# Listing the expert units in two passes, and loading the first six before the last rows are scattered

**Profile.** The page is one execution under the profiler, slowest core; times in us unless marked ns, Lnnn a source line. Parts: engine busy times, 40 slices in busy tenths (PEclk is TensorE's granted clock), DMA queues, the critical chain, the costliest instruction groups (busy, mean ns, idle before and its releaser), DMA issues.

```text
span 752.7 us, 15794 instructions
## 1 busy us (share of the span) xinstructions
PE 523.5 (70%) x4441; PEld 376.2 (50%) x4442; DVE 551.8 (73%) x1219; ACT 425.5 (57%) x781; POOL 379.0 (50%) x374
## 2 busy tenths in 40 slices
PE   1376725564469949999993577764699689999940
PEld 0132225563224327788882466653244367888830
DVE  4987677888679818788882478875978377888835
ACT  1289988993446516566660468744455276666610
POOL 4032103233777744778875112246777426668760
PEclk9999969887689979999997689977699899999985
DMA  9600000000111313443432310000113134343319
GB/s 282 178 0 0 1 0 1 0 1 15 43 46 54 96 49 70 84 92 88 91 75 84 123 56 2 1 23 32 48 50 103 47 69 88 85 88 88 79 51 330
DMA packets 95049, 51.10 MB, mean 68 GB/s; under 512 B 76026, under 2 KB 84180, under 8 KB 94996
## 3 DMA queue, kind: packets, MB, share of 16 engines
q1 hardware_dynamic: 85908, 31.67, 17.3%
q0 software_dynamic: 9088, 18.76, 7.9%
HBM read 16.27 MB, written 23.90 MB: 53 GB/s over the span
## 4 chain that ended last, share of the span: by engine, by line
PE 36%; DVE 18%; POOL 14%; issue 14%; ACT 7%; DMA 6%; SPq 4%; POOLq 0%; DVEq 0%; ACTq 0%
POOL routed_rows L660 12%; PE PC L1218 6%; PE PC L1016 4%; PE PC L1220 4%; PE PC L1219 4%; PE PA L1202 3%; PE PA L1203 2%; PE PA L1204 2%; DMA big<-routed_rows 2%; DVE BN L1238 2%; SPq L526 2%; DMA RR<-expert_results 2%; PE PA L995 1%; DVE big L1443 1%; PE PB L1202 1%
## 5 line engine op out<-in xcount | busy, mean ns | idle before, releaser
L716 POOL DMA_INDIRECT expert_results<-RR,DG x156 | 176.2, 1130 | 96.3 <-DVE RR L1795 54.1
L660 POOL DMA_INDIRECT routed_rows<-big,SLQ x128 | 137.3, 1073 | 55.7 <-issue 44.8
L951 ACT ACTIVATE SC<-PA,B1T,scl 128x256 f32<-128x256 f32 x208 | 100.5, 564 | 77.3 <-PE PA L1204 77.3
L1218 PE MATMUL PC<-W2H,big 128*128 x624 | 118.4, 222 | 5.1 <-issue 3.0
L1219 PE MATMUL PC<-W2H,big 128*128 x624 | 116.7, 219 | 0.0
L1220 PE MATMUL PC<-W2L,big 128*128 x624 | 116.6, 219 | 0.0
L1786 DVE SCALAR_TENSOR_TENSOR big<-SC,scl,big 128x1024 f16<-128x1024 f32 x78 | 100.2, 1284 | 2.8
L1218 PEld LDWEIGHTS PC<-W2H,big 128*128 128x128 f16 x624 | 60.5, 97 | 26.8 <-issue 17.5
L1202 PE MATMUL PA<-big,W1H 128*128 128x256 f16 x208 | 59.1, 284 | 18.7 <-DMA big<-routed_rows 17.2
L1016 PE MATMUL PC<-QW,big 128*128 128x128 f32 x256 | 41.1, 336 | 42.6 <-DVE big L1443 27.9
L607 POOL TENSOR_TENSOR RS<-VA,halfneg 128x4 f32<-128x4 f32 x24 | 28.0, 1168 | 82.0 <-DVE VA L1477 81.9
(11 more groups left out here) (271 smaller groups left out, 1254.8 us busy)
## 6 DMA issues: line engine op xcount, KB each, us to landing
RR<-expert_results SPq DMA_DIRECT2D x16, 512.0 KB, 4.3
routed_rows<-pad_zeros SPq DMA_DIRECT2D x23, 128.0 KB
expert_results<-RR,DG POOLq DMA_INDIRECT x156
X<-n_L_attn_a_hidden_states SPq DMA_DIRECT2D x2, 1024.0 KB, 6.8
big<-in_L_ffn_w SPq DMA_DIRECT2D x1, 2048.0 KB, 8.9
routed_rows<-big,SLQ POOLq DMA_INDIRECT x128, 2.4
out_x<-X SPq DMA_DIRECT2D x8, 256.0 KB, 5.4
big<-routed_rows SPq DMA_TRANSPOSE x78
```

The source lines that it names most:

```text
L660: pool.indirect_dma_start(routed, bass.IndirectOffsetOnAxis(ap=SLQ[:, slot, t, c:c + 1], axis=0), XHL[:, slot, t, c, :].bitcast(I32), None ...
L716: pool.indirect_dma_start(results, bass.IndirectOffsetOnAxis(ap=DG[:, k, r, 0:1], axis=0), YT[:, k, r, :], None).then_inc(result_stored[k] ...
L951: ins = act.activation(HF[:, k % 3, b * RU:(b + 1) * RU], up_out(k, b), ACT.Gelu, scale=INV1, bias=B1T[:, bass.ds(b1_at + b, 1)])
L1218: pe.matmul(o, hh, W2H[:, at], start=(b == 0), stop=False)
```

**Old kernel.**

- time, median of 3: 753.15 us (751.16 to 757.9)
- the profiled execution, its own time: 754.43 us
- its span: 752.7 us
- TensorE matmul busy: 523.5 us (70%)
- VectorE busy: 551.8 us (73%)
- ScalarE busy: 425.5 us (57%)
- GpSimd busy: 379.0 us (50%)
- scatters of rows (GpSimd, 128): 137.3 us, 1073 ns each
- scatters of results (GpSimd, 156): 176.2 us, 1130 ns each

**Reference program.**

```python
x = x + attn_a(layernorm(x))     # angular kernel attention, 512 keys
x = x + ffn(layernorm(x))        # layer 0
x = x + attn_b(layernorm(x))     # linear attention
x = x + ffn(layernorm(x))        # layer 1

def ffn(x):                      # 8 experts, the best 2 for each token, and a shared one
    top_w, top_i = jax.lax.top_k(x @ gate_w + gate_b, 2)
    gw = jax.nn.softmax(top_w)
    combine = (gw[:, :, None] * one_hot(top_i, 8)).sum(axis=1)
    for e in range(8):
        out += combine[:, e:e+1] * (gelu(x @ w1[e] + b1[e]) @ w2[e] + b2[e])
    return out + gelu(x @ ws1 + bs1) @ ws2 + bs2
```

**Change tried.** The table now lists 16 runs of units instead of 8: first, for each expert, the whole units that the rows of the first half fill (at least 9 in all, as an assertion says), then, for each expert, the units that are left. The counts of the first half are kept by routing for that. The loads of the first six units wait for the scatters of the first half's four groups; behind the sixth load SyncE waits for all pads and all scatters. The working array of the table doubles, and lies in a part of `big`.

```diff
+    FULL_UNITS = -(-(TOK - E * (RU - 1)) // RU)
+    assert FULL_UNITS >= RING
...
+        UM = carve([2 * E, TABLE])
...
-                sp.wait_ge(s["pads_stored"], 32 * (E * (layer + 1) + SPARE))
                 for k in range(4):
-                    sp.wait_ge(scattered[k], 16 * 2 * TPG * (NG // 4) * (layer + 1))
+                    sp.wait_ge(scattered[k], 16 * 2 * TPG * (NG // 4 * layer + 1))
+
+                def all_rows_stored():
+                    sp.wait_ge(s["pads_stored"], 32 * (E * (layer + 1) + SPARE))
+                    for k in range(4):
+                        sp.wait_ge(scattered[k], 16 * 2 * TPG * (NG // 4) * (layer + 1))
...
+                    if isinstance(u, int) and u == RING - 1:
+                        all_rows_stored()
...
+                    if half == 0:
+                        dve.tensor_tensor(CN[0:1, 0, :], PADF[0:1], region_of[0:1], ALU.subtract)
...
-                    step(dve.tensor_tensor(CN[one], PADF[one], region_of[one], ALU.subtract))
-                    step(dve.tensor_scalar(CNI[one], CN[one], float(RU - 1), None, ALU.add))
+                    step(dve.scalar_tensor_tensor(CN[one, 1, :], PADF[one], float(RU - 1), region_of[one], ALU.add,
+                                                  ALU.subtract))
+                    step(dve.tensor_copy(CNI[one], CN[one]))
+                    step(dve.tensor_scalar(NTI[one], CNI[one], RU.bit_length() - 1, None, ALU.logical_shift_right))
+                    step(dve.tensor_copy(NTF[one], NTI[one]))
+                    whole, most = NTF[one, 0, :], NTF[one, 1, :]
...
+                    step(dve.tensor_copy(LEN[one, 0, :], whole),
+                         dve.tensor_tensor(LEN[one, 1, :], most, whole, ALU.subtract))
...
+                    step(dve.scalar_tensor_tensor(after, whole, float(RU), after, ALU.mult, ALU.add))
...
-                    step(dve.tensor_tensor(begun, unit_no[one].unsqueeze(1).to_broadcast([1, E, TABLE]),
-                                           CUM[one].unsqueeze(2).to_broadcast([1, E, TABLE]), ALU.is_ge))
+                    step(dve.tensor_tensor(begun, unit_no[one].unsqueeze(1).to_broadcast([1, 2 * E, TABLE]),
+                                           CUM[one].unsqueeze(2).to_broadcast([1, 2 * E, TABLE]), ALU.is_ge))
                     step(dve.tensor_reduce(UE[one], by_unit, AX.X, ALU.add))
-                    step(dve.tensor_tensor(begun, begun, JUMP[one].unsqueeze(2).to_broadcast([1, E, TABLE]),
+                    step(dve.scalar_tensor_tensor(UE[one], UM[one, E - 1, :], float(-E), UE[one], ALU.mult, ALU.add))
+                    step(dve.tensor_tensor(begun, begun, JUMP[one].unsqueeze(2).to_broadcast([1, 2 * E, TABLE]),
                                            ALU.mult))
                     step(dve.tensor_reduce(UR[one], by_unit, AX.X, ALU.add))
```

More of the change, by code:

```diff
@@ L262, in build @@
         YS = carve([2, GT])
+        carved[0] += 2 * GT
+        UM = carve([2 * E, TABLE])
+        assert carved[0] <= YS_AT + (E + 8) * RS_TILES * ROW // 2
         carved[0] = YS_AT + (E + 8) * RS_TILES * ROW // 2
@@ L282, in build @@
         D1 = sb("D1", [P, E, HT])
-        CN, CNI, NTI = sb("CN", [P, E]), sb("CNI", [P, E], I32), sb("NTI", [P, E], I32)
+        CN, CNI, NTI = sb("CN", [P, 2, E]), sb("CNI", [P, 2, E], I32), sb("NTI", [P, 2, E], I32)
         PADF, PADI = sb("PADF", [P, E]), sb("PADI", [P, E], I32)
-        NTF, CUM, JUMP = sb("NTF", [P, E]), sb("CUM", [P, E]), sb("JUMP", [P, E])
-        UE, UR, UM = sb("UE", [P, TABLE]), sb("UR", [P, TABLE]), sb("UM", [P, E, TABLE])
+        NTF, CUM, JUMP = sb("NTF", [P, 2, E]), sb("CUM", [P, 2 * E]), sb("JUMP", [P, 2 * E])
+        LEN, jump_base = sb("LEN", [P, 2, E]), sb("jump_base", [P, 2 * E])
+        UE, UR = sb("UE", [P, TABLE]), sb("UR", [P, TABLE])
         URI = sb("URI", [P, TABLE], I32)
@@ L428, in build @@
         GATE_STEPS = 5
-        CONSTS, SCALE_STEPS, TABLE_STEPS, SMALL = 31, 10, 14, 10
+        CONSTS, SCALE_STEPS, TABLE_STEPS, SMALL = 33, 10, 17, 10
         def roots(norm):
@@ L586, in _ @@
             const(pool.tensor_scalar(down_e[:, 0, :], iota_e[:, 0, :], -1.0, float(E), ALU.mult, ALU.add))
+            const(pool.memset(jump_base[:], float(REGION)))
+            const(pool.memset(jump_base[:, E - 1:E], float(REGION - E * REGION)))
             const(pool.memset(chain_on[:], 1.0))
@@ L1709, in table, with step @@
                     n = [layer * TABLE_STEPS]
-                    def step(ins):
+                    def step(*several):
                         n[0] += 1
-                        ins.then_inc(s["table_step"], 1)
+                        several[-1].then_inc(s["table_step"], 1)
                         dve.wait_ge(s["table_step"], n[0])
                     one = slice(0, 1)
-                    step(dve.tensor_tensor(CN[one], PADF[one], region_of[one], ALU.subtract))
-                    step(dve.tensor_scalar(CNI[one], CN[one], float(RU - 1), None, ALU.add))
+                    step(dve.scalar_tensor_tensor(CN[one, 1, :], PADF[one], float(RU - 1), region_of[one], ALU.add,
[4 more added lines that the diff above has]
+                    whole, most = NTF[one, 0, :], NTF[one, 1, :]
                     if layer:
@@ L1724, in table @@
                     step(dve.tensor_copy(PADI[one], PADF[one]))
[L1725 to L1728, removed]
+                    step(dve.tensor_copy(LEN[one, 0, :], whole),
+                         dve.tensor_tensor(LEN[one, 1, :], most, whole, ALU.subtract))
+                    step(dve.tensor_tensor_scan(CUM[one], onesf[one, 0:2 * E], LEN[one].rearrange("p a e -> p (a e)"),
+                                                0.0, ALU.mult, ALU.add))
+                    step(dve.scalar_tensor_tensor(JUMP[one], NTF[one].rearrange("p a e -> p (a e)"), float(-RU),
+                                                  jump_base[one], ALU.mult, ALU.add))
+                    after = JUMP[one, E - 1:2 * E - 1]
+                    step(dve.scalar_tensor_tensor(after, whole, float(RU), after, ALU.mult, ALU.add))
                     begun, by_unit = UM[one], UM[one].rearrange("p e u -> p u e")
-                    step(dve.tensor_tensor(begun, unit_no[one].unsqueeze(1).to_broadcast([1, E, TABLE]),
-                                           CUM[one].unsqueeze(2).to_broadcast([1, E, TABLE]), ALU.is_ge))
+                    step(dve.tensor_tensor(begun, unit_no[one].unsqueeze(1).to_broadcast([1, 2 * E, TABLE]),
+                                           CUM[one].unsqueeze(2).to_broadcast([1, 2 * E, TABLE]), ALU.is_ge))
                     step(dve.tensor_reduce(UE[one], by_unit, AX.X, ALU.add))
-                    step(dve.tensor_tensor(begun, begun, JUMP[one].unsqueeze(2).to_broadcast([1, E, TABLE]),
+                    step(dve.scalar_tensor_tensor(UE[one], UM[one, E - 1, :], float(-E), UE[one], ALU.mult, ALU.add))
+                    step(dve.tensor_tensor(begun, begun, JUMP[one].unsqueeze(2).to_broadcast([1, 2 * E, TABLE]),
                                            ALU.mult))
```

**After the run.** Run time went down by 1.5%.

| | before | after |
|---|---|---|
| time, median of 4 runs each | 755.26 us (751.16 to 757.9) | 744.8 us (737.64 to 747.37) |
| ratio | | 0.9851, 95% interval 0.9807 to 0.9896 |
| span of the profiled execution | 752.7 us | 745.1 us |

A forecast was written before the change was run, and what follows sets the result against it. The prediction took the wait for all scatters to set the start of the routed work, whose own pace TensorE sets. From 753 us it took off 19 us and added 6 us for the table: 740 us, range 732 to 749 us.

The forecast's parts named there:

- 19 us won: At both layers' hand-over to the routed experts: about 10 and 6 us of idle time, plus 1.5 us each for the clock.
- The wait that goes: TensorE's idle time before the routed work, set by the wait for all scatters: about 10 us in layer 0, 6 us in layer 1.
- When the loads start: First six loads, waiting only for table and pads, can be issued at about 250 us and land before the shared work ends.
- The routed stage's own pace does not change: Routed stage of each layer: its pace, set by TensorE, and its number of units were to stay the same.
- 1.5 us in each layer for the clock: Start of the routed work: a TensorE clock that does not fall at the hand-over gives back an estimated 1.5 us each time.
- The table's price of 6 us: Table-making in the shared stage: longer reductions and products, three added steps, 2.5 to 3 us per layer, charged in full.
- The strongest way to be slower: Table delays the shared stage 3 us in both layers, and units after the sixth still await the last scatter: 759 us.

**Why the prediction was right, and which of its terms were not.**

The prediction was 740 us (732 to 749), from 19 us won and 6 us paid; the kernel took 744.8 us, ratio 0.9851. The direction and the mechanism were right, while the terms were mis-sized in opposite directions, so that the total came nearer than its terms is in part luck.

**The main cause.** The wait of the first six loads for all scatters set the start of the routed work, and without it the routed units start as soon as the shared work ends, with their rows in place. Call shared stretch the time from TensorE's first shared matmul of a layer to its first routed one, and routed stretch the time from there to its last routed matmul. When the old wait was put back under the new listing, the shared and routed stretches of both layers took 395.74 us against 382.25 us: 13.5 of the 14.7 us by which the change had shortened them from 396.97 us. The kernel then took 753.67 us beside 756.9 us for the kernel before, timed with it.

**The wait that goes: right.** The prediction took about 10 us of idle time for it in layer 0 and 6 us in layer 1. TensorE's gap before its first routed matmul was 8.84 us in layer 0 and 5.41 us in layer 1, and after the change there is none in either.

**When the loads start: wrong, without effect.** The loads of layer 0 were expected at about 250 us. They began at 264.73 us, because SyncE first stores the eight pads (zero rows behind the regions), until 263.9 us. They were still 11.75 us early.

**"The routed stage's own pace does not change", and 1.5 us in each layer for the clock: too small, and the larger miss.** The routed stretches became 5.1 and 4.5 us shorter. In the kernel before, two things held their start at about the same pace: TensorE's clock, at half (1.2 of 2.4 GHz) for 5.14 and 4.58 us, and the loads, which SyncE starts one every 2.6 us. The prediction counted the clock and left out the pace of the loads. With 38 extra matmuls keeping the clock at full speed in the old wait of layer 0, TensorE still needed 9.09 us from its first up to its first down matmul, where it had needed 9.05 us: it waited 0.65 to 1.23 us for each of the first four loads. With the loads ahead and the clock full, as after the change, the same work took 5.87 us. So 3.2 of the 5.1 us were won there, and the full clock alone gives none of them. The early loads alone could give 1.1 us at most, by an estimate: at the clock of the kernel before TensorE's own work was 7.95 of the 9.05 us. Some 2.1 us need both; no run has the early loads at half clock. In layer 1 the same part went from 9.43 to 5.88 us, 3.55 of the 4.5 us. The other 1.9 us of layer 0 lie later in the stretch: by the first matmul of the twelfth unit 4.8 of the 5.1 us were won (it came 33.3 us into the stretch before, 28.5 us after), and the chain of waits of the kernel before runs through SyncE's loads up to there. No run isolated them. With the old wait put back under the new listing, the clock was at full speed from the start of layer 1's routed stretch, and the stretch still took 122.63 us against 119.59 us, with waits of 1.00, 1.14 and 1.25 us for loads.

**The table's price of 6 us: right in kind, too small.** The prediction read VectorE's 9.55 busy us from 242 to 252 us as those of the table, but the table ran from 237.3 to 242.4 us; VectorE was as full there (9.51 of 10 us from 232 to 242 us). The table's length grew as estimated, from 5.09 to 7.7 us, and TensorE's gap behind it from 1.82 to 4.36 us and from 1.86 to 4.46 us, so the delay did count in full. What was missing is the clock behind the gap. In these gaps, with no matmul running, TensorE's granted clock fell to half; it stayed there for 3.41 us in layer 0 and 6.83 us in layer 1, and rose again while TensorE worked. Windows of the kernel after, cut to it (start:end, length; busy us of PE, PEld, DVE, ACT and POOL; then the clock, 0.50):

```profile
252.66:256.07 3.41, 2.83 (x7) 1.04 (x8) 3.38 (x5) 0.00 (x0) 2.73 (x3) 0.50 0.37 85
570.10:576.93 6.83, 5.44 (x13) 1.76 (x13) 5.86 (x7) 0.00 (x0) 5.57 (x5) 0.50 0.50 127
```

In the chain of waits of the kernel after (start, length, what) the 512-column matmuls follow each other at 0.22 us before the gap and at 0.43 us behind it:

```profile
246.39 0.22 PE PA L1133
...
253.85 0.43 PE PC L1189
```

The Trainium skill, page "TensorE: Matmul & The Clock Gate", section "Wait — 56ns, not 53.3ns?", gives 426.7 ns and 215.7 ns for such matmuls at 1.2 and 2.4 GHz; this trace agrees, with 0.43 and 0.22 us. By an estimate from 0.43 and 0.22 us, half of the time in which TensorE worked at half clock is lost: 1.4 us of 2.83 in layer 0 and 2.7 us of 5.44 in layer 1, beside the 2.5 and 2.6 us of the longer gaps. That is 3.9 us in layer 0, where a wait of 8.84 us went and the shared stretch became 5.0 us shorter, and 5.3 us in layer 1, where a wait of 5.41 us went and the shared stretch stayed as it was (72.59 and 72.54 us).

That the burst is what costs was shown by cutting it: the same steps in three pieces, with VectorE's busy time unchanged, left gaps of 1.00 and 0.60 us in layer 0, full clock behind them, shared stretches of 67.68 and 66.83 us, and a time of 733.5 us. With the table's two reductions made twice the gap was 7.18 us.

**The sum.** The prediction's terms give 13 us, and the stretches became 14.7 us shorter: the prediction took 3.6 and 3.0 us too little for the routed stretches, some 3 us too little for the table in all, and 1.75 us too much for the idle time. The time fell by 10.5 us, less than the stretches of the profiled executions, whose attention stages took 7.1 us more after the change for a reason that stays open. The strongest way to be slower, in which units after the sixth would stall behind the last scatter, did not occur: in the first layer TensorE waits for no load at the start of the routed work any more (its longest wait for another engine there, 0.24 us, is for VectorE).

**What to carry to other kernels.**

A wait at the hand-over of two stages hides whatever the stage before does too late: the longer table was free with the wait in place (ratio 0.9952 to before) and cost 9 to 10 us without it (9.7 us of the shared stretches came back when it was cut in pieces), so after removing a wait look next at what it covered. Count as its gain not the idle time alone but also the ramp behind it, since a ring that is filled ahead takes the pace of its loads (2.6 us each here) off the start, and an engine that doesn't wait kept its clock here. Serial bookkeeping on an engine that is nearly full belongs in pieces between the units of work: one burst of 7.7 us stopped TensorE for 4.4 us and then cost it its clock, three pieces stopped it for 1.6 us in all and left the clock full.

**What the runs showed of the hardware.**

A half clock can be free: 48 matmuls of 256 columns took 7.95 us of TensorE at a mean clock of 0.72 and 5.74 us at full clock, in windows of 9.05 and 9.09 us, because loads set the pace. Once they don't, it counts: with the loads ahead and the clock full the window took 5.87 us, less than the 7.95 us.

The table's reduction takes 2 ns for each further element where its comparison takes 1: from 320 to 640 elements the reduction went from 760 to 1378 ns (1.93 ns each), the comparison from 478 to 814 ns (1.05 ns each). The reduction reads its 16 rows across, 40 elements apart, and the comparison reads along them; whether the spacing is the reason was not tried.
